# The mean layer's node work as one unrolled pipeline over blocks of 128 rows

## Chip, cores and metric

One core of one Trainium2 chip runs the kernel. The metric is the device time of one execution in microseconds (us). The engines are TensorE (PE in the profile, its weight loads PEld), VectorE (DVE), ScalarE (ACT), GpSimd (POOL) and SyncE (SP), which issues transfers.

## The reference

Four graph layers follow one another, each as `x = layernorm(x + layer(x))` on 2500 nodes with 256 features and 80000 edges. The layer whose node work is changed is the first, a mean over neighbours, and the work that is changed reaches into the first product of the second layer:

```python
sums   = segment_sum(x[src], dst)
counts = segment_sum(ones, dst)
aggr   = sums / maximum(counts, 1.0)[:, None]
out    = aggr @ W_l.T + x @ W_r.T + b_r
x      = (t - mean(t)) / sqrt(var(t) + eps)     # t = x + out
h      = x @ W_node.T + b_node                  # second layer, for its edges
```

## The kernel before, in words

The program is a chain of phases; each ends in a barrier of all engines and in a reset of its semaphores. Node data stay on chip: `xs` (the features) and `agg` (the neighbour sums, with the count in column 256) hold 2500 nodes as W = 20 blocks of 128 rows. `edges_mean` fills `agg`. `nodes_mean` and the `layernorm` and `project` that it calls do the node work, and write the table `h` to memory, one block of 128 rows and 128 KB per transfer. `edges_spline` then gathers from `h` for 80000 edges.

The node work is in three parts, each with a barrier at its end:

- **Product loop** (`nodes_mean`, L430 to L508), two blocks per round of a hardware loop. VectorE divides the sums of a block by the counts (L454, "the mean"). GpSimd copies the block of `xs` to `row` (L499). TensorE turns both with four transposes (L471), ScalarE copies the result on chip (L508), and TensorE multiplies by `wl` and `wr` (L478). VectorE adds the bias to `xs` (L457), adds the product (L446), and takes the statistics of the block (L448). At the end it clears all of `agg` (L461). TensorE turns block w+1 ahead of the product of block w.
- **Normalisation** (`layernorm`): VectorE makes mean and variance of all blocks (L532), ScalarE the root (L526), VectorE the reciprocal (L536) and 20 normalised blocks (L538).
- **Projection loop** (`project`): for each block GpSimd copies (L580), TensorE turns (L591), ScalarE copies (L563), TensorE multiplies by `wn` (L596), VectorE adds the bias into `made` (L571, "the table row"), SyncE stores it (L603). Here TensorE turns a block only after the product of the block before.

Inside a hardware loop the address of a block is a register value, so an engine also runs small register instructions ahead of such an operation. Each engine takes its instructions in the order of the program and waits at the one whose semaphore is not there.

Of the kernel before, what the change touches and what calls it, by code (L numbers as in the profile page):

```python
# [11 lines left out]
P = 128  # L12
N = 2500
E = 80000
D = 256
# [91 lines left out]
def col(t, i):  # L107
    return t[:, bass.DynSlice(i, 1)]
# [312 lines left out]
def nodes_mean(nc, k, sb, ps, sem):  # L421

    ctx = ExitStack()
    with ctx:
        def tmp(name, shape, dt=FP32):
            return ctx.enter_context(nc.sbuf_tensor(name, shape, dt))
        rc = tmp("n0_rc", [P, W])
        mean = tmp("n0_mean", [P, 2, D])
        row = tmp("n0_row", [P, 2, D])
        opT = tmp("n0_opT", [P, 2, 2 * DC, P])  # L430
        turn = [ctx.enter_context(nc.psum_tensor(f"n0_turn{b}", [P, 2 * DC, P], FP32)) for b in range(2)]
        prod = [ctx.enter_context(nc.psum_tensor(f"n0_prod{b}", [P, 512], FP32)) for b in range(2)]
        mean_ready, brought, turned, copied, multiplied, biased, xs_in, ch = (
            sem("n0_" + n) for n in ("mean_ready", "brought", "turned", "copied", "multiplied", "biased", "xs_in", "ch"))
        with nc.Block() as block:
            @block.vector
            def _(dve):
                link = Chain(dve, ch)
                V = nc.vector
                link(V.tensor_scalar(rc[:, :], k.agg[:, :, D], 1.0, None, ALU.max))  # L440
                link(V.reciprocal(rc[:, :], rc[:, :]))

                def take(w, b):
                    dve.wait_ge(biased, w + 1)
                    dve.wait_ge(multiplied, w + 1)
                    V.tensor_tensor(at(k.xs, w, D), at(k.xs, w, D), prod[b][:, 0:D], ALU.add).then_inc(xs_in, 1)  # L446
                    dve.wait_ge(xs_in, w + 1)
                    V.bn_stats(at(k.stats, w), at(k.xs, w, D))  # L448

                for i in rounds(dve, W // 2):  # L450
                    for b in range(2):
                        w = i * 2 + b
                        wait(dve, turned, w - 1)
                        V.tensor_scalar(mean[:, b, :], at(k.agg, w, D), col(rc, w), None, ALU.mult).then_inc(mean_ready, 1)  # L454

                        dve.wait_ge(brought, w + 1)
                        V.tensor_tensor(at(k.xs, w, D), at(k.xs, w, D), k.br[:, :], ALU.add).then_inc(biased, 1)  # L457
                        if not isinstance(i, int) or w >= 1:
                            take(w - 1, 1 - b)
                take(W - 1, 1)  # L460
# [1326 lines left out]
```

## Time and profile before

| what | value |
|---|---|
| time, median of 3 runs | 4841.8 us (4838.1 to 4844.78) |
| profiled execution: its time, its span | 4853.0 us, 4851.2 us |
| TensorE busy | 3928.9 us, 81% of the span |
| VectorE busy | 3321.0 us, 68% |
| GpSimd busy | 2642.1 us, 54% |
| ScalarE busy | 2048.3 us, 42% |
| the node work that is changed | from 896.8 us to 1037.8 us of the span |

The span runs from the first to the last instruction; the time adds what lies around it. The profiled execution is one of its own, beside the three timed ones. A share of busy time over the whole span mixes phases with different limits, so the rows further down are of this phase alone. Phases are apart by barriers: nothing of the next phase starts before the last engine has finished the one before.

### The profile page before, as it was taken

What the parts mean: (1) busy time and instruction counts of PE and PEld (TensorE: products, weight loads), DVE (VectorE), ACT (ScalarE), POOL (GpSimd) and SP (SyncE); (2) the same over time, 40 slices, a digit from 0 to 9 for tenths busy, and PEclk for the clock granted to TensorE, in tenths of its full rate; (3) what the DMA queues carried; (4) which work ended last, traced back from release to release, by engine and by line L of the source; (5) the groups of instructions that cost most, each with busy time, mean ns of one, the idle gap of its engine ahead of it and who ended that gap; (6) DMA issues with size and microseconds to landing.
All of it is one profiled execution on the core that took longest, in us unless ns stands there. A gap on an engine that the chain in (4) does not pass through costs nothing. (4 is left out here: it accounts for less than half of the span.)

```text
span 4851.2 us, 98647 instructions
## 1 busy us (share of the span) xinstructions
PE 3928.9 (81%) x19650; PEld 3239.7 (67%) x19651; DVE 3321.0 (68%) x10349; ACT 2048.3 (42%) x6323; POOL 2642.1 (54%) x2771
## 2 busy tenths in 40 slices
PE   4777777679999999968477777773599999999993
PEld 2444444458888888857355555552299999999993
DVE  3333333358888888878577777776488888888887
ACT  0000000112222222255688888887155555555552
POOL 5777777336666666610466766660144454454441
PEclk6666666789999999978799999996799999999996
DMA  4333333137777777700333333330266666666662
GB/s 134 105 105 105 105 105 105 38 115 211 211 213 213 212 211 213 213 5 0 90 96 98 98 95 94 99 90 1 81 171 172 171 171 169 174 171 171 173 171 66
DMA packets 356205, 635.33 MB, mean 131 GB/s; under 512 B 60374, under 2 KB 246622, under 8 KB 356070
## 3 DMA queue, kind: packets, MB, share of 16 engines
q0 software_dynamic: 149696, 437.90, 34.5%
q1 hardware_dynamic: 206373, 196.23, 12.1%
q14 instruction: 125, 1.02, 0.1%
q8 instruction: 11, 0.18, 0.0%
HBM read 620.83 MB, written 13.06 MB: 131 GB/s over the span
## 5 line engine op out<-in xcount | busy, mean ns | idle before, releaser
L369 DVE TENSOR_TENSOR agg<-agg,l_seg 128x257 f32 (+1 forms) x1332 | 555.2, 417 | 685.1 <-PE l_seg L417 544.5
L354 POOL DMA_INDIRECT l_rows<-p_table,l_idx x664 | 629.9, 949 | 650.7 <-ACT l_idx L345 546.4
L733 PE MATMUL l_prod<-we,l_attr 128*128 128x256 f32 x3984 | 924.1, 382 | 8.1 <-DMA l_attr<-in_ea 8.1
L354 POOL DMA_INDIRECT l_rows<-h_table,l_idx x664 | 683.8, 1030 | 352.5 <-ACT l_idx L345 241.5
L354 POOL DMA_INDIRECT l_rows<-x_table,l_idx x672 | 635.2, 945 | 373.5 <-ACT l_idx L345 197.0
L733 PEld LDWEIGHTS l_prod<-we,l_attr 128*128 128x128 f32 x3984 | 733.5, 190 | 98.6 <-DMA l_attr<-in_ea 8.5
L417 PE MATMUL l_seg<-l_rows,l_hot 128*128 128x257 f32 x1328 | 611.8, 609 | 225.7 <-DMA l_rows<-in_x,l_idx 210.8
L354 POOL DMA_INDIRECT l_rows<-in_x,l_idx x664 | 627.9, 946 | 219.1 <-issue 195.2
L417 PEld LDWEIGHTS l_seg<-l_rows,l_hot 128*128 128x128 f32 x1328 | 353.8, 294 | 483.4 <-issue 255.1
L1629 PE MATMUL l_p_core<-w,l_hidT 128*128 128x256 f32 x2656 | 626.9, 379 | 0.0
L1198 PE MATMUL l_seg<-l_scaled,l_hot 128*128 128x257 f32 x1344 | 410.0, 432 | 260.6 <-ACT l_scaled L1020 197.0
L345 ACT ACTIVATE l_idx<-src_t 128x2 int32 (+1 forms) x1339 | 258.8, 194 | 763.5 <-PE l_seg L417 758.0
L1629 PEld LDWEIGHTS l_p_core<-w,l_hidT 128*128 128x128 f32 x2656 | 504.4, 190 | 65.5
L675 ACT ACTIVATE l_high<-l_msg 128x512 fp32r<-128x512 f32 x332 | 209.3, 630 | 793.9 <-DVE l_msg L702 793.9
L361 DVE TENSOR_SCALAR l_hot<-iota,rel_t 128x128 fp32r<-128x128 f32 (+1 forms) x1992 | 520.6, 323 | 2.0 <-PEq L1735 0.8
L1198 PEld LDWEIGHTS l_seg<-l_scaled,l_hot 128*128 128x128 f32 x1344 | 248.6, 205 | 343.6 <-ACT l_scaled L1020 314.0
L1550 ACT ACTIVATE l_gate<-l_gsum 128x512 f32<-128x512 f32 x332 | 210.1, 633 | 552.7 <-DVE l_gsum L1586 552.7
L1075 DVE CUSTOM_DVE_ANT_0 l_junk<-l_rows,l_base 128x256 f32<-128x256 f32 x672 | 280.1, 417 | 102.0 <-PE l_base L1191 81.5
L696 DVE TENSOR_TENSOR l_edge<-l_prod,l_bias 128x512 f32<-128x512 f32 x332 | 229.5, 691 | 165.0 <-PE l_prod L733 165.0
L1020 ACT ACTIVATE l_scaled<-l_rows,l_fsrc 128x256 f32<-128x256 f32 x672 | 301.3, 497 | 0.0
L1562 DVE TENSOR_TENSOR l_stack<-l_attr,l_stack 64x256 fp32r<-64x256 f32 x333 | 140.7, 422 | 197.7 <-ACT l_stack L1531 197.7
L1610 PE MATMUL l_p_hid<-ident,l_rows 128*128 128x128 f32 x1328 | 254.4, 273 | 13.7 <-DMA l_rows<-p_table,l_idx 13.7
(309 smaller groups left out, 8090.8 us busy)
## 6 DMA issues: line engine op xcount, KB each, us to landing
l_attr<-in_ea SPq DMA_DIRECT2D x332, 384.0 KB
l_attr<-in_ea SPq DMA_DIRECT2D x666, 64.0 KB
l_rows<-x_table,l_idx POOLq DMA_INDIRECT x672, 2.8
l_rows<-in_x,l_idx POOLq DMA_INDIRECT x664
l_rows<-h_table,l_idx POOLq DMA_INDIRECT x664
l_rows<-p_table,l_idx POOLq DMA_INDIRECT x664
p_table<-n_made SPq DMA_DIRECT2D x20, 256.0 KB, 2.0
x_table<-xs SPq DMA_DIRECT2D x20, 128.5 KB
```

The costliest lines, as they stand in the source:

```text
L345: nc.scalar.activation(idx[:, j, :], table_cols(k.src_t, u), ACT.Copy).then_inc(idx_set, 1)
L354: nc.gpsimd.indirect_dma_start(rows[:, j, e, :], None, table, bass.IndirectOffsetOnAxis(idx[:, j, e:e + 1], 0)).then_inc(gathered[j], 16)
L361: last = nc.vector.tensor_scalar(hot[:, j, e, :], k.iota[:, :], col(k.rel_t, u * G + e), None, ALU.is_equal)
L369: nc.vector.tensor_tensor(at(k.agg, w, width), at(k.agg, w, width), seg[:, 0:width], ALU.add).then_inc(added, 1)
L417: last = nc.tensor.matmul(seg[j][:, 0:AW], hot[:, j, e, :], rows[:, j, e, :], start=(e == 0), stop=(e == G - 1))
L696: nc.vector.tensor_tensor(edge[:, j % 2, :, :], prod[j][:, :, :], bias[:, :, :], ALU.add).then_inc(edge_in, 1)
L733: last = mm(prod[j][:, e, :], attr[:, j, e, c, :], k.we[:, c, :], start=(c == 0), stop=(c == KC1 - 1))
L1020: nc.scalar.activation(scaled[:, j % 2, e, 0:D], rows[:, j, e, 0:D], ACT.Copy, scale=fsrc[:, j // HB, j % HB, e:e + 1]).then_inc(scaled_in, 1)
L1075: V.tensor_tensor_reduce(out=junk[:, j % 2, e, :], in0=rows[:, j, e, 0:D], in1=base[j % 2][:, e, 0:D], scale=1.0, scalar=0.0, op0=ALU.mult ...
L1198: last = mm(seg[j % 2][:, 0:AW], hot[:, j, e, :], scaled[:, j % 2, e, :], start=(e == 0), stop=(e == G - 1))
L1610: mm(p_hid[b][:, c, e * P:(e + 1) * P], rows[:, j, e, f], k.ident[:, :], is_transpose=True, start=(e == 0), stop=False)
L1629: last = mm(p_core[b][:, e, :], hidT[:, b, c, e, :], k.w2[:, c, :], start=False, stop=(e == G - 1 and c == DC - 1))
```

## The change

The three parts become one phase, `nodes_mean`, written out for the 20 blocks with no hardware loop and one barrier at the end. Each engine works on several blocks at a time: while TensorE multiplies block w, it also projects block w-2 and turns the normalised block w-1. Beside the order, these things change:

- TensorE reads `xs` itself (L495, L510), so GpSimd's 40 copies go. The bias `br` is added by GpSimd (L535) once the block is turned, and no longer by VectorE. GpSimd also clears `agg`, block by block (L536).
- Variance, root, reciprocal and normalised block are made per block (L463, L551, L467, L469), on one column each where it was all 20 at once. `eps` is added by ScalarE's root.
- The table row (L474) goes to one of four buffers, and waits for the store of the row four blocks before it.

```diff
--- before.py
+++ after.py
@@ -425,88 +425,142 @@
...
+        mv = tmp("n0_mv", [P, W, 2])
+        rstd = tmp("n0_rstd", [P, W])
+        eps = tmp("n0_eps", [P, 1])
         mean = tmp("n0_mean", [P, 2, D])
-        row = tmp("n0_row", [P, 2, D])
         opT = tmp("n0_opT", [P, 2, 2 * DC, P])
+        lnT = tmp("n0_lnT", [P, 2, DC, P])
+        made = tmp("n0_made", [P, 4, D])
         turn = [ctx.enter_context(nc.psum_tensor(f"n0_turn{b}", [P, 2 * DC, P], FP32)) for b in range(2)]
         prod = [ctx.enter_context(nc.psum_tensor(f"n0_prod{b}", [P, 512], FP32)) for b in range(2)]
-        mean_ready, brought, turned, copied, multiplied, biased, xs_in, ch = (
-            sem("n0_" + n) for n in ("mean_ready", "brought", "turned", "copied", "multiplied", "biased", "xs_in", "ch"))
+        lturn = [ctx.enter_context(nc.psum_tensor(f"n0_lturn{b}", [P, 4, P], FP32)) for b in range(2)]
+        lprod = [ctx.enter_context(nc.psum_tensor(f"n0_lprod{b}", [P, 512], FP32)) for b in range(2)]
+        (mean_ready, turned, copied, multiplied, biased, xs_in, stats_in, var_in, root_in, rec_in, normed, lturned, lcopied, lmult, made_in, ch) = (
+            sem("n0_" + n) for n in ("mean_ready", "turned", "copied", "multiplied", "biased", "xs_in", "stats_in", "var_in", "root_in",
+                                     "rec_in", "normed", "lturned", "lcopied", "lmult", "made_in", "ch"))
+        stored = [sem(f"n0_stored{b}") for b in range(4)]
         with nc.Block() as block:
             @block.vector
             def _(dve):
                 link = Chain(dve, ch)
                 V = nc.vector
+                V.memset(eps[:, :], LN_EPS)
                 link(V.tensor_scalar(rc[:, :], k.agg[:, :, D], 1.0, None, ALU.max))
                 link(V.reciprocal(rc[:, :], rc[:, :]))
 
-                def take(w, b):
+                def average(w):
+                    wait(dve, turned, w - 1)
+                    V.tensor_scalar(mean[:, w % 2, :], k.agg[:, w, 0:D], rc[:, w:w + 1], None, ALU.mult).then_inc(mean_ready, 1)
+
+                def take(w):
                     dve.wait_ge(biased, w + 1)
                     dve.wait_ge(multiplied, w + 1)
-                    V.tensor_tensor(at(k.xs, w, D), at(k.xs, w, D), prod[b][:, 0:D], ALU.add).then_inc(xs_in, 1)
+                    V.tensor_tensor(k.xs[:, w, 0:D], k.xs[:, w, 0:D], prod[w % 2][:, 0:D], ALU.add).then_inc(xs_in, 1)
                     dve.wait_ge(xs_in, w + 1)
-                    V.bn_stats(at(k.stats, w), at(k.xs, w, D))
-
...
-                link(V.memset(k.agg[:, :, :], 0.0))
+                    V.bn_stats(k.stats[:, w, :], k.xs[:, w, 0:D]).then_inc(stats_in, 1)
+                    dve.wait_ge(stats_in, w + 1)
+                    V.bn_aggr(mv[:, w, :], k.stats[:, w, :]).then_inc(var_in, 1)
+
+                def normalise(w):
+                    dve.wait_ge(root_in, w + 1)
+                    V.reciprocal(rstd[:, w:w + 1], rstd[:, w:w + 1]).then_inc(rec_in, 1)
+                    dve.wait_ge(rec_in, w + 1)
+                    V.tensor_scalar(k.xs[:, w, 0:D], k.xs[:, w, 0:D], mv[:, w, 0:1], rstd[:, w:w + 1], ALU.subtract, ALU.mult).then_inc(normed, 1)
+
+                def table_row(w):
+                    dve.wait_ge(lmult, w + 1)
+                    wait(dve, stored[w % 4], w // 4 * 16)
+                    V.tensor_tensor(made[:, w % 4, :], lprod[w % 2][:, 0:D], k.bn[:, :], ALU.add).then_inc(made_in, 1)
+
+                average(0)
+                average(1)
+                for w in range(W + 3):
+                    if w < W:
+                        take(w)
+                    if 3 <= w:
+                        table_row(w - 3)
+                    if w + 2 < W:
+                        average(w + 2)
+                    if w < W:
+                        normalise(w)
 
             @block.tensor
             def _(pe):
-                def turn_rows(w, b):
+                def turn_rows(w):
                     pe.wait_ge(mean_ready, w + 1)
-                    pe.wait_ge(brought, w + 1)
                     wait(pe, copied, w - 1)
-                    for n, rows in enumerate((mean, row)):
+                    for n, rows in enumerate((mean[:, w % 2, :], k.xs[:, w, 0:D])):
                         for c in range(DC):
-                            last = nc.tensor.transpose(turn[b][:, n * DC + c, :], rows[:, b, c * P:(c + 1) * P], k.ident[:, :])
+                            last = nc.tensor.transpose(turn[w % 2][:, n * DC + c, :], rows[:, c * P:(c + 1) * P], k.ident[:, :])
                     last.then_inc(turned, 1)
 
-                def multiply(w, b):
+                def multiply(w):
                     pe.wait_ge(copied, w + 1)
                     wait(pe, xs_in, w - 1)
                     for c in range(2 * DC):
-                        last = nc.tensor.matmul(prod[b][:, 0:D], opT[:, b, c, :], (k.wl if c < DC else k.wr)[:, c % DC, :],
+                        last = nc.tensor.matmul(prod[w % 2][:, 0:D], opT[:, w % 2, c, :], (k.wl if c < DC else k.wr)[:, c % DC, :],
                                                 start=(c == 0), stop=(c == 2 * DC - 1))
                     last.then_inc(multiplied, 1)
 
...
+                def turn_normed(w):
+                    pe.wait_ge(normed, w + 1)
+                    wait(pe, lcopied, w - 1)
+                    for c in range(DC):
+                        last = nc.tensor.transpose(lturn[w % 2][:, c, :], k.xs[:, w, c * P:(c + 1) * P], k.ident[:, :])
+                    last.then_inc(lturned, 1)
+
+                def project_row(w):
+                    pe.wait_ge(lcopied, w + 1)
+                    wait(pe, made_in, w - 1)
+                    for c in range(DC):
+                        last = nc.tensor.matmul(lprod[w % 2][:, 0:D], lnT[:, w % 2, c, :], k.wn[:, c, :], start=(c == 0), stop=(c == DC - 1))
+                    last.then_inc(lmult, 1)
+
+                turn_rows(0)
+                for w in range(W + 2):
+                    if w + 1 < W:
+                        turn_rows(w + 1)
+                    if w < W:
+                        multiply(w)
+                    if 2 <= w:
+                        project_row(w - 2)
+                    if 1 <= w <= W:
+                        turn_normed(w - 1)
 
             @block.gpsimd
             def _(pool):
-
-                for i in rounds(pool, W // 2):
-                    for b in range(2):
-                        w = i * 2 + b
-                        wait(pool, turned, w - 1)
-                        nc.gpsimd.tensor_copy(row[:, b, :], at(k.xs, w, D)).then_inc(brought, 1)
+                for w in range(W):
+                    pool.wait_ge(turned, w + 1)
+                    nc.gpsimd.tensor_tensor(k.xs[:, w, 0:D], k.xs[:, w, 0:D], k.br[:, :], ALU.add).then_inc(biased, 1)
+                    nc.gpsimd.memset(k.agg[:, w, :], 0.0)
 
             @block.scalar
             def _(act):
...
-        layernorm(nc, k, sem, "n0", k.wn, k.bn, D, k.h)
+                def copy_rows(w):
+                    act.wait_ge(turned, w + 1)
+                    wait(act, multiplied, w - 1)
+                    nc.scalar.activation(opT[:, w % 2, :, :], turn[w % 2][:, :, :], ACT.Copy).then_inc(copied, 1)
+
+                copy_rows(0)
+                for w in range(W + 1):
+                    if w + 1 < W:
+                        copy_rows(w + 1)
+                    if w < W:
+                        act.wait_ge(var_in, w + 1)
+                        nc.scalar.activation(rstd[:, w:w + 1], mv[:, w, 1:2], ACT.Sqrt, bias=eps[:, 0:1]).then_inc(root_in, 1)
+                    if 1 <= w:
+                        act.wait_ge(lturned, w)
+                        wait(act, lmult, w - 2)
+                        nc.scalar.activation(lnT[:, (w - 1) % 2, :, :], lturn[(w - 1) % 2][:, 0:DC, :], ACT.Copy).then_inc(lcopied, 1)
+
+            @block.sync
+            def _(sp):
+                for w in range(W):
+                    sp.wait_ge(made_in, w + 1)
+                    sp.dma_start(k.h[w * P:(w + 1) * P, :], made[:, w % 4, :]).then_inc(stored[w % 4], 16)
+                for b in range(4):
+                    sp.wait_ge(stored[b], W // 4 * 16)
```

VectorE's instructions in the product loop before, one round of two blocks (REGISTER_ALU and ISA rows are the register work; `n_` stands for the phase's buffers):

```order
L454 TENSOR_SCALAR n_mean<-agg,n_rc 128x256
L456 REGISTER_ALU
L457 REGISTER_ALU
L457 TENSOR_TENSOR xs<-xs,br 128x256
L446 ISA
L446 TENSOR_TENSOR xs<-xs,n_prod 128x256
L448 ISA
L448 BN_STATS stats<-xs 128x6
L454 ISA
L454 TENSOR_SCALAR n_mean<-agg,n_rc 128x256
```

And VectorE in the changed kernel, one block from the fourth block on, with the first rows of the next:

```order
L459 TENSOR_TENSOR xs<-xs,n_prod 128x256
L461 BN_STATS stats<-xs 128x6
L463 BN_AGGR n_mv<-stats 128x2
L474 TENSOR_TENSOR n_made<-n_lprod,bn 128x256
L454 TENSOR_SCALAR n_mean<-agg,n_rc 128x256
L467 RECIPROCAL n_rstd<-n_rstd 128x1
L469 TENSOR_SCALAR xs<-xs,n_mv,n_rstd 128x256
```

Between the statistics of a block and the mean of a later one, which were neighbours, now stand the variance (L463) and the table row of the block three before (L474). The reciprocal and the normalised block come behind the mean. The register rows are gone.

TensorE in the projection loop before, one block (`n_lturn` and `n_lprod` are the projection's buffers), and ahead of it the end of the product loop:

```order
L471 MATMUL n_turn<-ident,n_mean 128x128 x2
L471 MATMUL n_turn<-ident,n_row 128x128 x2
L478 MATMUL n_prod<-wl,n_opT 128x256 x2
L478 MATMUL n_prod<-wr,n_opT 128x256 x2
L478 MATMUL n_prod<-wl,n_opT 128x256 x2
L478 MATMUL n_prod<-wr,n_opT 128x256 x2
L435 UNCONDITIONAL_BRANCH
L582 UNCONDITIONAL_BRANCH
L591 MATMUL n_lturn<-ident,n_lrow 128x128 x2
L596 MATMUL n_lprod<-wn,n_lnT 128x256 x2
```

And TensorE in the changed kernel, one block in the middle and the start of the next:

```order
L495 MATMUL n_turn<-ident,n_mean 128x128 x2
L495 MATMUL n_turn<-ident,xs 128x128 x2
L502 MATMUL n_prod<-wl,n_opT 128x256 x2
L502 MATMUL n_prod<-wr,n_opT 128x256 x2
L517 MATMUL n_lprod<-wn,n_lnT 128x256 x2
L510 MATMUL n_lturn<-ident,xs 128x128 x2
L495 MATMUL n_turn<-ident,n_mean 128x128 x2
```

The projection's product and transposes (L517, L510) now stand between the product of one block (L502) and the transposes of the next one's mean (L495), behind which the next product is queued.

## Rows read from the trace of the kernel before

**Rows 1.** Stretches: length; busy PE, PEld, DVE, ACT, POOL; clock; DMA share; GB/s

```profile
896.80:979.50 82.70, 50.24 (x240) 38.55 (x240) 30.36 (x82) 11.94 (x20) 7.94 (x20) 0.96 0.00 0
...
985.30:994.50 9.20, 0.00 (x0) 0.00 (x0) 8.44 (x42) 1.50 (x2) 0.00 (x0) 0.50 0.00 0
994.50:1034.90 40.40, 30.11 (x120) 20.84 (x120) 8.27 (x20) 7.67 (x20) 7.96 (x20) 0.90 0.18 62
1200.00:1500.00 300.00, 300.00 (x1555) 264.16 (x1554) 254.59 (x584) 70.36 (x195) 200.19 (x195) 1.00 0.76 212
```

**Rows 2.** Timeline, one block of the product loop: start us, us, engine, line, operation [idle before]

```profile
970.34 0.44 PE L471 MATMUL n_turn<-ident,n_mean 128*128 128x128 f32 x2 [1.72 <-DVE n_mean L454]
...
970.83 1.03 PE L478 MATMUL n_prod<-wl,n_opT 128*128 128x256 f32 x4
...
971.70 1.03 PE L478 MATMUL n_prod<-wr,n_opT 128*128 128x256 f32 x4
973.06 0.42 DVE L446 TENSOR_TENSOR xs<-xs,n_prod 128x256 f32 x1 [2.45 <-PE n_prod L478]
973.63 0.43 DVE L448 BATCH_NORM_STATS2 stats<-xs  x1
973.97 0.34 DVE L454 TENSOR_SCALAR n_mean<-agg,n_rc 128x256 f32 x1
...
974.37 0.44 PE L471 MATMUL n_turn<-ident,n_mean 128*128 128x128 f32 x2 [1.64 <-DVE n_mean L454]
```

**Rows 3.** Timeline, the product loop's last block, outside the loop

```profile
977.45 1.03 PE L478 MATMUL n_prod<-wr,n_opT 128*128 128x256 f32 x4
978.59 0.42 DVE L446 TENSOR_TENSOR xs<-xs,n_prod 128x256 f32<-128x256 f32 x1 [0.74 <-PE n_prod L478]
979.04 0.43 DVE L448 BATCH_NORM_STATS2 stats<-xs 128x6 f32<-128x256 f32 x1
980.49 4.34 DVE L461 MEMSET agg<- 128x5140 f32 x1 [1.02 <-issue]
```

**Rows 4.** Timeline, the normalisation stage

```profile
985.32 1.28 ACT L526 ACT_TABLE_LOAD   x1 [9.67 <-PEq L435]
985.36 1.43 DVE L532 BATCH_NORM_AGGREGATE n_mv<-stats 128x2 f32<-128x6 f32 x20 [0.53 <-PEq L435]
...
987.03 0.22 ACT L526 ACTIVATE n_rstd<-n_rstd 128x20 f32<-128x20 f32 x1 [0.43 <-DVE n_rstd L534]
987.36 0.28 DVE L536 RECIPROCAL n_rstd<-n_rstd 128x20 f32<-128x20 f32 x1 [0.35 <-ACT n_rstd L526]
987.67 6.55 DVE L538 TENSOR_SCALAR xs<-xs,n_mv,n_rstd 128x256 f32<-128x256 f32 x20
```

**Rows 5.** Timeline, one block of the projection loop

```profile
1014.34 0.38 PE L591 MATMUL n_lturn<-ident,n_lrow 128*128 128x128 f32 x2
...
1014.75 0.38 ACT L563 ACTIVATE n_lnT<-n_lturn 128x256 f32<-128x256 f32 x1 [1.44 <-PE n_lturn L591]
...
1015.19 1.13 PE L596 MATMUL n_lprod<-wn,n_lnT 128*128 128x256 f32 x4 [0.47 <-ACT n_lnT L563]
...
1016.47 0.42 DVE L571 TENSOR_TENSOR n_made<-n_lprod,bn 128x256 f32 x1 [1.40 <-PE n_lprod L596]
```

**Rows 6.** Timeline, the last table row and the next stage's first instruction

```profile
1034.70 0.42 DVE L571 TENSOR_TENSOR n_made<-n_lprod,bn 128x256 f32 x1 [1.40 <-PE n_lprod L596]
...
1037.78 0.39 ACT L345 ACTIVATE l_idx<-src_t 128x2 int32<-128x2 int32 x3 [4.41 <-PEq L1735]
```

**Rows 7.** Timeline, VectorE in the product loop's first block

```profile
897.83 0.42 DVE L457 TENSOR_TENSOR xs<-xs,br 128x256 f32<-128x256 f32 x1
...
898.17 0.35 DVE L454 TENSOR_SCALAR n_mean<-agg,n_rc 128x256 f32<-128x256 f32 x1
...
903.67 0.42 DVE L446 TENSOR_TENSOR xs<-xs,n_prod 128x256 f32<-128x256 f32 x1 [4.83 <-PE n_prod L478]
```

**Rows 8.** GpSimd's copies in the next layer's node stage: duration ns min/median/max

```profile
L783 POOL COPY n_row<-agg x20: 388/402/1837, 2076.2 to 2255.8; 128x256 f32 x18, 128x256 f32<-128x256 f32 x2
```

More of the change, by code:

```diff
@@ L445, in take @@
                     dve.wait_ge(multiplied, w + 1)
-                    V.tensor_tensor(at(k.xs, w, D), at(k.xs, w, D), prod[b][:, 0:D], ALU.add).then_inc(xs_in, 1)
+                    V.tensor_tensor(k.xs[:, w, 0:D], k.xs[:, w, 0:D], prod[w % 2][:, 0:D], ALU.add).then_inc(xs_in, 1)
                     dve.wait_ge(xs_in, w + 1)
-                    V.bn_stats(at(k.stats, w), at(k.xs, w, D))
-                for i in rounds(dve, W // 2):
-                    for b in range(2):
-                        w = i * 2 + b
[L453 to L459, printed above, removed]
@@ L460, in _ @@
-                take(W - 1, 1)
-                link(V.memset(k.agg[:, :, :], 0.0))
+                    V.bn_stats(k.stats[:, w, :], k.xs[:, w, 0:D]).then_inc(stats_in, 1)
[6 more added lines that the diff above has]
+                    V.tensor_scalar(k.xs[:, w, 0:D], k.xs[:, w, 0:D], mv[:, w, 0:1], rstd[:, w:w + 1], ALU.subtract, ALU.mult).then_inc(normed, 1)
@@ L477, in multiply @@
                     for c in range(2 * DC):
-                        last = nc.tensor.matmul(prod[b][:, 0:D], opT[:, b, c, :], (k.wl if c < DC else k.wr)[:, c % DC, :],
+                        last = nc.tensor.matmul(prod[w % 2][:, 0:D], opT[:, w % 2, c, :], (k.wl if c < DC else k.wr)[:, c % DC, :],
                                                 start=(c == 0), stop=(c == 2 * DC - 1))
                     last.then_inc(multiplied, 1)
-                turn_rows(0, 0)
-                for i in rounds(pe, W // 2 - 1):
-                    for b in range(2):
-                        w = i * 2 + b
-                        turn_rows(w + 1, 1 - b)
-                        multiply(w, b)
@@ L488, in _ @@
-                turn_rows(W - 1, 1)
-                multiply(W - 2, 0)
-                multiply(W - 1, 1)
+                def turn_normed(w):
[10 more added lines that the diff above has]
+                    last.then_inc(lmult, 1)
@@ L492, in _ @@
+                turn_rows(0)
[8 more added lines that the diff above has]
+                        turn_normed(w - 1)
             @block.gpsimd
             def _(pool):
-                for i in rounds(pool, W // 2):
-                    for b in range(2):
-                        w = i * 2 + b
-                        wait(pool, turned, w - 1)
-                        nc.gpsimd.tensor_copy(row[:, b, :], at(k.xs, w, D)).then_inc(brought, 1)
+                for w in range(W):
+                    pool.wait_ge(turned, w + 1)
+                    nc.gpsimd.tensor_tensor(k.xs[:, w, 0:D], k.xs[:, w, 0:D], k.br[:, :], ALU.add).then_inc(biased, 1)
+                    nc.gpsimd.memset(k.agg[:, w, :], 0.0)
@@ L501, in _ @@
             @block.scalar
             def _(act):
-                for i in rounds(act, W // 2):
-                    for b in range(2):
-                        w = i * 2 + b
-                        act.wait_ge(turned, w + 1)
-                        wait(act, multiplied, w - 1)
-                        nc.scalar.activation(opT[:, b, :, :], turn[b][:, :, :], ACT.Copy).then_inc(copied, 1)
-        layernorm(nc, k, sem, "n0", k.wn, k.bn, D, k.h)
+                def copy_rows(w):
+                    act.wait_ge(turned, w + 1)
+                    wait(act, multiplied, w - 1)
+                    nc.scalar.activation(opT[:, w % 2, :, :], turn[w % 2][:, :, :], ACT.Copy).then_inc(copied, 1)
```

## Prediction

> **What bounds the kernel now.** I read the stretches of this phase first [rows 1], for how much of the span the change can reach. The product loop takes 82.7 us, the normalisation 9.2 us, the projection loop 40.4 us. With the clearing between the first two and the end of the phase it is 141 us, from 896.8 to 1037.8 us [rows 1, 6]. In the product loop TensorE is busy for 50.2 of 82.7 us and VectorE for 30.4 us, so no engine is full: the loop is bound by a chain through both. In the normalisation TensorE does nothing, and the clock is at its lower level (0.50). The last of these rows is a stretch of the phase behind: TensorE busy for 300 of 300 us. The barrier lets it start when this phase is over, so a phase that ends earlier moves all the rest forward whole. What the change saves in these 141 us is therefore saved in the time.
>
> Then I read one block in the timeline [rows 2], for the chain. TensorE turns a block at 970.34, multiplies at 970.83 and 971.70, and is done 2.39 us after it began. VectorE adds the product at 973.06, takes statistics at 973.63, makes the mean of a later block at 973.97, and TensorE turns that one at 974.37. Here one trip is 4.03 us, and 20 of them fill the stretch (82.7 / 20 = 4.1). TensorE is idle for 1.64 us ahead of the last row, "<-DVE n_mean": it is in order, and the next product stands behind transposes that wait for VectorE. The projection loop shows the same in another form: a product at 1015.19, its table row at 1016.47, and waits for ScalarE's copies between [rows 5].
>
> **The change, part by part.** I forecast the new phase from its start and compare its end with the old one.
>
> *Start.* Both kernels make reciprocals and two means, turn two blocks and multiply the first at the low clock. The first product is added at 903.67 [rows 7]. The bias add that leaves VectorE here lies in its idle time. I keep 903.7.
>
> *The new round.* The chain is the same as in rows 2, since the mean of block w+2 still stands behind the add of block w, and TensorE's transposes and the next product behind that mean. Its terms are:
> - TensorE, transposes and product of a block: 2.39 us [rows 2].
> - End of product to the add: outside a hardware loop 977.45 + 1.03 to 978.59, 0.11 us [rows 3]. In the loop it was 0.33 us (972.73 to 973.06), with register instructions between [rows 2]. The new code has none, so 0.11.
> - Add to statistics: 0.45 us outside the loop [rows 3], 0.57 in it [rows 2].
> - Statistics to variance: this wait is new, and no row shows it. Lower bound: an instruction that waits for nothing follows the statistics after 0.34 us [rows 2]. Upper bound: the in-loop wait between two VectorE steps, 0.57. It is the same kind of step as add to statistics, and the durations are equal (0.42 and 0.43), so 0.45.
> - Variance of one block: 1.43 / 20 = 0.07 us [rows 4], and 0.2 if a short instruction alone costs as much as a root (0.22) [rows 4].
> - Table row: an add of this shape occupies VectorE for 0.34 us (897.83 to 898.17) before the next may start [rows 7]. Its own product was made a round earlier, and its buffer was stored four rounds earlier, so it waits for nothing.
> - Mean to transposes: 0.40 us [rows 2].
>
> Sum: 2.39 + 0.11 + 0.45 + 0.45 + 0.07 + 0.34 + 0.40 = 4.21 us. A round without a table row is 3.87. So the round gets a little longer than the 4.03 to 4.1 of before: the loop's register work that goes (0.34 us) pays for most of what VectorE gets.
>
> *What hides in it.* TensorE now also projects (0.87, the spacing of two such products in rows 2) and turns the normalised block (half of the 0.49 between 970.34 and 970.83). With its own 0.49 + 1.74 it has 3.3 us of work in 4.21. The projection lies exactly in the gap in which it waited for the mean, so it costs nothing as long as its operands are there. They are: the normalised block needs add to variance (0.90), then about 0.2, root to reciprocal 0.33, reciprocal to block 0.31 [rows 4] and 0.40 to TensorE, 2.1 us from the add, and TensorE comes to it a round later. If that cover were gone, each round would cost up to 1.1 us more. ScalarE has 0.60 (its copy of four turned tiles, estimated as 11.94 / 20 from rows 1), 0.22 and 0.38 us per block [rows 4, 5]. Its copy of the normalised block is queued behind the root, which waits for the variance, but the product that needs it is most of a round away. The table load (1.28 us [rows 4]) falls behind the first two copies, where ScalarE waits anyway. The reciprocal and the normalised block stand behind the mean, in VectorE's wait for the next product (over 2 us).
>
> *GpSimd.* Its add and its clearing of 257 columns have no row. Below: its copy of such a block, 0.40 us. Above: that copy when it was held up, 1.84 us [rows 8], for each of the two, 3.7 us together. Both ends are under 4.21, and the add has a whole round until it is needed. I take about 1 us for the pair, by the undisturbed copy, and nothing on the path.
>
> The Trainium skill has a price for that add: "GPSIMD Engine Reference", section 3.1, gives about 2.6 cycles per element for an add of two inputs, an estimate of 0.55 us for 256 columns at 1.2 GHz. No run so far shows it, and by it the sum would be the same.
>
> *Removed.* Two barriers, the clearing (4.34 us [rows 3]), the normalisation by itself, 40 copies on GpSimd, and a restart of TensorE at the low clock. They need no price of their own, since I take the end of the old phase from its rows.
>
> *Stores.* The 20 transfers stay, spread over the phase. Only the last one's end is waited for, as before.
>
> *Sum.* From 903.67: three rounds without a table row, 3 x 3.87 = 11.6. Then 15 rounds of 4.21 = 63.2, up to block 18 at 978.4. The last product waits for no mean: it follows the product of block 18 (1.74), a projection (0.87) and a pair of transposes (0.22), 2.8 us. So the last add is at 981.3. Tail: add to root 1.1; ScalarE's copy of block 18 behind the root, 0.1, and 0.44 until its product [rows 5]; that product 0.87; then transposes, copy, product and table row of block 19, 0.41 + 0.44 + 1.28 = 2.13 [rows 5]. That is 4.6 us, and the last table row is at 985.9. From there to the next phase it was 3.08 us [rows 6], and stays so: 989.0. Before it was 1037.8: **48.8 us less**. The profiled execution took 4853.0 us, so 4804.2 for one like it. It lay 11.2 us above the median of the runs shown, and 4841.8 - 48.8 gives **4793.0**.
>
> *Bounds.* High: every chained step as in the loop, 0.12 + 0.12 + 0.22 more, and a variance of 0.2, together 0.59 per round, 18 rounds, +10.6 us: 4803.6. Low: the variance waits only 0.34, and the start is 0.3 us quicker, 18 x 0.11 + 0.3 = 2.3 us less: 4790.7. The three runs of before lie within 7 us, which adds 3.5 on each side: about 4787 to 4807.
>
> **The rivals.**
> - *The root's trip gets into the chain.* If the mean waited for the normalised block of this round, or TensorE's transposes of it came late, a round would grow by the trip of 0.2 + 0.33 + 0.31 + 0.40 = 1.24 us: 19 x 1.24 = 23.6, 4816.6. For it: TensorE, ScalarE and VectorE are all in order and each holds several blocks. Against: in VectorE's rows the mean stands ahead of the reciprocal, and TensorE asks for the block a round later. 5 in 100.
> - *VectorE and GpSimd in each other's way.* GpSimd's copy takes 0.40 us in most blocks of the next layer's node stage, and up to 1.84 us in others [rows 8], where VectorE is at long work. Turned round, the mean would wait for GpSimd's add or clearing in each round: 1.84 - 0.40 = 1.44, x 18 = 26, 4819. Against: GpSimd starts when the transposes end, 0.7 us into the round, and a pair of about 1 us is done before VectorE's add at 2.5 us. It reaches the mean (at 3.8) only if the pair takes over 3.1 us. 5 in 100. The Trainium skill, "SBUF — State Buffer", section "Who interferes with whom", says that a VectorE instruction with two inputs on chip and a GpSimd instruction that reads there exclude each other. By that rule VectorE's adds here, with one input from PSUM, would be free of it; the trace agrees as far as it goes, with 0.40 and 1.84 us.
> - *GpSimd becomes the bound, and the kernel gets slower.* The mechanism is the add and clearing on GpSimd alone: every product's add waits for them. Above 4.21 us for the pair each further us costs 20 us. At 4.21 + 48.8 / 20 = 6.65 us nothing is left of the gain, and at 7.5 us the kernel takes 4841.8 + 17 = 4859. For it: the pair has no row. Against: it would have to be nearly twice the held-up bound. 1 in 100.
> - *The clock.* TensorE waits about 0.9 of 4.21 us in each round. If its clock fell to 0.50, its 2.39 us would double: 18 x 2.39 = 43 us, 4836. Against: the product loop ran at 0.96 with longer waits [rows 1]. 1 in 100.
> - *Something smaller that the rows don't show*, between the high bound and 4815, such as the store of a row that holds its buffer: 6 in 100.
>
> **How the numbers follow.** The forecast with its bounds has 82 in 100. 5, 5, 1, 1 and 6 are the others. Below 4787 there is little to find (a round cannot lose more than its chained waits). The range 4785 to 4808 holds about 82 in 100. A change of 0.2% is 9.7 us, about what a measurement of this kernel can tell from none. All but the third rival and part of the fourth stay more than that below 4841.8: faster 0.97, same 0.02, slower 0.01.
>
> **What would show it.** The phase should take 92 us, from its first VectorE instruction to the next phase's first. The add of the product (L459) should come every 4.2 us, the idle time of TensorE ahead of the mean's transposes (L495) should be about 0.9 us, and the projection's product (L517) should follow the main product with no wait. Clock 1.00 from about 904 us to the end of the phase. GpSimd's two instructions should end ahead of L459. The next phase should last as long as before. I am wrong if the round is over 4.7 us, if the idle time ahead of L495 is laid to GpSimd, or if the next phases take back what this one gives.

## The result: slower by 0.3%, and the profile after

| | before | after |
|---|---|---|
| median of 20 interleaved runs | 4838.6 us | 4859.9 us |
| lowest to highest | 4831.0 to 4853.6 us | 4840.1 to 4870.5 us |
| profiled execution | 4853.0 us | 4846.9 us |

The ratio is 1.0034, 95% interval 1.0022 to 1.0047. The forecast was 4793.0 us, in a range of 4785 to 4808 us. It missed by 67 us, and on the wrong side.

The stretches of the profile after, one row for each phase: length; busy PE, PEld, DVE, ACT, POOL; clock; DMA share; GB/s. In order they are the mean layer's nodes, the spline layer's edges, its nodes, the edges of the third layer (`edges_ball`), that layer's nodes with the last layer's edges, and the end:

```profile
899.90:991.70 91.80, 71.53 (x360) 58.40 (x360) 43.14 (x144) 24.68 (x62) 18.59 (x40) 0.97 0.09 29
991.70:2030.10 1038.40, 1029.43 (x5312) 905.71 (x5312) 870.48 (x1994) 240.36 (x664) 684.27 (x664) 0.99 0.74 210
2030.10:2268.00 237.90, 151.98 (x680) 126.44 (x680) 194.18 (x193) 135.81 (x243) 9.79 (x20) 0.87 0.05 11
2268.00:3289.60 1021.60, 675.74 (x3364) 543.22 (x3364) 682.08 (x4055) 789.23 (x3062) 635.19 (x672) 0.90 0.32 88
3289.60:4774.30 1484.70, 1348.65 (x8540) 1230.56 (x8540) 1148.82 (x2681) 793.54 (x1977) 637.74 (x684) 0.96 0.52 150
4774.30:4845.10 70.80, 0.00 (x0) 0.00 (x0) 57.82 (x205) 1.41 (x3) 0.00 (x0) 0.50 0.11 36
```

The same stretches of the profile before, cut at the first VectorE instruction of each phase:

```profile
896.80:1037.80 141.00, 80.35 (x360) 59.39 (x360) 51.63 (x146) 21.14 (x43) 15.89 (x40) 0.90 0.05 19
1037.80:2076.20 1038.40, 1029.05 (x5312) 905.15 (x5312) 871.32 (x1994) 240.41 (x664) 683.85 (x665) 0.99 0.75 210
2076.20:2335.80 259.60, 176.16 (x680) 145.60 (x680) 194.72 (x194) 134.21 (x243) 17.96 (x20) 0.76 0.05 10
2335.80:3293.60 957.80, 668.05 (x3364) 535.21 (x3364) 677.54 (x4054) 789.08 (x3062) 635.20 (x672) 0.92 0.35 93
3293.60:4777.90 1484.30, 1348.28 (x8540) 1230.24 (x8540) 1148.93 (x2681) 793.63 (x1977) 637.81 (x684) 0.96 0.53 150
4777.90:4851.20 73.30, 0.00 (x0) 0.00 (x0) 57.88 (x205) 1.44 (x3) 0.00 (x0) 0.50 0.10 35
```

Row by row: the changed phase takes 91.8 us for 141.0, **49.2 less**. The spline layer's edges take 1038.4 in both. Its node phase takes 21.7 less, which can't be put down to the change: two profiles of one and the same kernel (a_long and a_long_again, below) have 261.2 and 239.9 us for this phase, and the executions took 4784.2 and 4762.6 us. Over all the kernels here it takes from 238 to 261 us, and is most of the spread of the runs. And the edges of the third layer, two phases behind the change, take **63.8 more**. No line of that phase was changed: VectorE executes 4055 instructions for 4054, with the same busy time within 1%.

*The changed phase.* One block in the timeline, which answers to [rows 2] and [rows 5] (start us, us, engine, line, operation [idle before <-releaser]):

```profile
925.74 0.42 DVE L459 TENSOR_TENSOR xs<-xs,n_prod 128x256 f32<-128x256 f32 x1 [2.03 <-PE n_prod L502]
926.19 0.43 DVE L461 BATCH_NORM_STATS2 stats<-xs 128x6 f32<-128x256 f32 x1
...
926.65 0.18 DVE L463 BATCH_NORM_AGGREGATE n_mv<-stats 128x2 f32<-128x6 f32 x1
926.75 0.39 DVE L474 TENSOR_TENSOR n_made<-n_lprod,bn 128x256 f32<-128x256 f32 x1
...
927.06 0.35 DVE L454 TENSOR_SCALAR n_mean<-agg,n_rc 128x256 f32<-128x256 f32 x1
...
927.46 0.44 PE L495 MATMUL n_turn<-ident,n_mean 128*128 128x128 f32 x2 [0.75 <-DVE n_mean L454]
...
928.20 0.64 POOL L535 TENSOR_TENSOR xs<-xs,br 128x256 f32<-128x256 f32 x1 [3.33 <-PE n_turn L495]
...
928.78 0.31 POOL L536 MEMSET agg<- 128x257 f32 x1
...
929.95 0.42 DVE L459 TENSOR_TENSOR xs<-xs,n_prod 128x256 f32<-128x256 f32 x1 [2.02 <-PE n_prod L502]
```

The round is 929.95 - 925.74 = 4.21 us, term by term as forecast, and TensorE is idle for 0.75 us in it, for VectorE's mean and not for GpSimd.

*The third layer's edges.* In `edges_ball` VectorE runs a hardware loop of 16 pairs of tiles per turn, 20 turns. Waits of VectorE, TensorE and ScalarE in the loop of the kernel before (waiter, line, releaser: us in total, times, longest):

```profile
PE l_seg L1198 <- DVE agg L369: 63.6, 33, 3.4
DVE l_gap L1094 <- issue: 56.2, 19, 3.4
ACT l_hotT L1013 <- PE l_turn L1182: 50.2, 29, 3.2
DVE l_junk L1075 <- issue: 4.0, 12, 2.0
```

And of the kernel after, where the lines lie 54 further down:

```profile
PE l_seg L1252 <- DVE agg L369: 116.4, 40, 6.2
ACT l_hotT L1067 <- PE l_turn L1236: 105.4, 29, 6.0
DVE l_gap L1148 <- issue: 57.9, 19, 3.3
DVE l_junk L1129 <- issue: 47.5, 21, 2.9
```

"Issue" is time in which VectorE waited for nothing that the profile shows. Before, it happens once per turn, at the loop's first operation (`l_gap`), for 3.0 us. After, there is a second stall in each turn, at `l_junk`: 47.5 us for 4.0. TensorE and ScalarE then wait 53 and 55 us more for VectorE's results. VectorE's timeline at a loop head after:

```profile
2601.91 0.17 DVE L1185 TENSOR_SCALAR l_z<-l_sn 128x8 f32<-128x8 f32 x1
2605.08 0.17 DVE L1148 SCALAR_TENSOR_TENSOR l_gap<-l_dot,l_rows 128x8 f32<-128x8 f32 x1 [3.00 <-issue]
2607.73 0.42 DVE L1129 CUSTOM_DVE_ANT_0 l_junk<-l_rows,l_base 128x256 f32<-128x256 f32 x1 [2.48 <-issue]
```

and before:

```profile
2610.62 0.17 DVE L1131 TENSOR_SCALAR l_z<-l_sn 128x8 f32<-128x8 f32 x1
2613.66 0.17 DVE L1094 SCALAR_TENSOR_TENSOR l_gap<-l_dot,l_rows 128x8 f32<-128x8 f32 x1 [2.88 <-issue]
2614.02 0.42 DVE L1075 CUSTOM_DVE_ANT_0 l_junk<-l_rows,l_base 128x256 f32<-128x256 f32 x1 [0.18 <-PE l_base L1191]
```

The queue that brings instructions explains the pair. In the loop before it moved (packets, MB):

```profile
q14 instruction: 104, 0.85, 0.3%
```

and in the loop after:

```profile
q14 instruction: 121, 0.99, 0.3%
```

That is five packets a turn before and six after, of 8192 bytes each. A second queue (q8) brings packets of 16384 bytes, 3 or 4 of them in the whole phase in either kernel, so it has no part in the difference. With its register, wait and branch records VectorE executes 405 instructions in a turn. The packets of one turn, set against VectorE's records in the trace (how many instructions behind the loop head VectorE was when the packet came, and us from the head; the two clocks of the trace were aligned with one constant for all kernels, some 0.6 us; it shifts every entry alike, by up to 7 instructions, and leaves the distances between kernels as they are):

```
before  0 (-0.8)   19 (1.7)  108 (11.2)  235 (24.5)  361 (37.2)             turn 44.1 us
after   0 (-2.0)    0 (-0.7)   3 (1.8)    21 (4.3)   152 (18.0)  286 (31.3)  turn 47.6 us
```

In running code a packet comes every 126 to 134 instructions in these two rows. Before, VectorE jumps back, waits 3 us until the packet with the head is there (-0.8), and has the next one (1.7) long before it needs it. After, it runs three instructions and stands still again until the next packet (1.8) has come; so it does in all 19 turns looked at. The packet behind that of the head comes 2.5 us after it in both kernels. Before, VectorE is still in the head's packet then; after, it has used that up.

### The profile page after: what moved, and what is told of

Same layout as the page of the kernel before. It is cut to its first block and busy times, and to the rows that moved or that the text cites. A ratio compares the mean times of both kernels' runs of the same rounds, so it can differ in the third digit from the quotient of the medians.

```text
span 4845.1 us, 98265 instructions
## 1 busy us (share of the span) xinstructions
PE 3906.5 (81%) x19650; PEld 3230.4 (67%) x19651; DVE 3316.2 (68%) x10347; ACT 2053.5 (42%) x6342; POOL 2637.6 (54%) x2771
```

## The experiments

All were run in five rounds beside the kernel before, which the ratios go by. The edits that say "n clearings" put this in VectorE's program ahead of the loop, in `edges_ball`. 8 of them take 0.3 us, 84 take 2.7 us and 128 take 4 us, ahead of what is counted as the edge phase here:

```diff
             @block.vector
             def _(dve):
+                for n in range(8):
+                    nc.vector.memset(junk[:, 0, 0, n:n + 1], 0.0)
                 nc.vector.memset(x_low[:, :, AW:].bitcast(FP32), 0.0)
```

The runs of before on the same chip had medians from 4837 to 4844 us. The clearings compute nothing that is used; they only move what stands behind them in VectorE's code. All kernels compute the whole reference. "Edges" below is the third layer's edge phase in the profiled execution.

| kernel | clearings | edges, us | second stall | packets a turn | median, us | ratio to before |
|---|---|---|---|---|---|---|
| before | 0 | 957.8 | no | 5 | 4838.6 | |
| b_pad56 | 56 | 963.0 | no | 5 | 4847.0 | 1.0023 (1.0010 to 1.0035) |
| b_pad64 | 64 | 961.5 | no | 5 | 4846.8 | 1.0021 (1.0010 to 1.0033) |
| b_pad84 | 84 | 1023.7 | yes | 6 | 4904.0 | 1.0127 (1.0106 to 1.0148) |
| after | 0 | 1021.6 | yes | 6 | 4859.9 | 1.0034 (1.0022 to 1.0047) |
| a_act8 | 8, ScalarE | 1030.1 | yes | 6 | 4841.8 | 1.0002 (0.9987 to 1.0017) |
| a_pad8 | 8 | 962.5 | no | 5 | 4799.6 | 0.9916 (0.9895 to 0.9937) |
| a_pad128 | 128 | 1023.5 | yes | 6 | 4849.5 | 1.0024 (1.0010 to 1.0039) |
| a_pad200 | 200 | 959.6 | no | 5 | 4815.5 | 0.9948 (0.9930 to 0.9966) |

**Take the stall away: 8 clearings in after.**

> The changed kernel with eight clears at the same place. Theory A: both stalls go, 58 + 46 us of them and some 18 us that followed from them, so the phase falls from 1022 to about 895 us, and the kernel to about 4735 us (4855 less 120). Rival B: no change, 4840 to 4870 us. Rival C: the second stall goes and the first stays, about 4795 us.

The second stall was gone and the phase back at 962.5 us. The waits of its loop:

```profile
DVE l_gap L1150 <- issue: 59.4, 19, 3.4
...
DVE l_junk L1131 <- issue: 6.1, 21, 2.2
```

The first stall stays (59.4 us), the second is 6.1 us for 47.5. This is the outcome of rival C; that both stalls go, which theory A has, did not happen. The time fell to 0.9916 of before, 51 to 30 us less. The gain of 48.8 us that was forecast lies in that interval, near its end: the medians are 38 us apart, 4837.3 and 4799.6, with three runs at 4785 to 4790 us and three at 4809 to 4812. The changed phase took 92.5 us here, and the edges 4.7 us more than the 957.8 of before.

**The same with 200.**

> The changed kernel with 200 clears, 256 places behind the kernel before. Theory A with blocks of 256 instructions: the loop lies within its blocks as in the kernel before, one stall per turn, phase 958 us plus what 200 clears cost (about 12 us at 0.06 us each), so about 4838 - 49 + 12 = 4800 us. If the blocks have another size, the number of stalls differs. Rival B: 4852 to 4882 us.

One stall a turn, 959.6 us: that many clearings work too, so their number need not be small. The forecast came from blocks of 256 instructions; packets of 128 give the same here. The median of 4815.5 us is 15 above the number expected, for clearings of 6 us; two runs lie at 4794 and four at 4815 to 4819.

**Make the stall in before: 56 clearings.** Listed side by side, the loop of VectorE stands 56 instructions further on in the kernel after.

> The kernel before with 56 tiny clears on VectorE ahead of the third edge phase (the ball layer), nothing else changed; 56 is by how many places the change moves VectorE's code of that phase's loop. Theory A (the change's loss is where VectorE's loop lies in its instruction stream): the loop gets the changed kernel's two stalls per turn, 3.0 us ahead of l_gap and some 2.4 us ahead of the first l_junk, so the phase grows by about 64 us, from 958 to about 1020 us, and the kernel takes about 4900 us. Rival B (the loss comes from another engine's moved code, TensorE's by 161 places, ScalarE's by 38, or from the state the new node phase leaves behind): one stall per turn as before, and no change beyond the 3 us that the clears cost, about 4842 us.

This missed: no second stall, five packets, as rival B has it. Either the place was not the cause, or 56 was not the whole shift. The list does not hold every instruction that VectorE executes, waits above all.

**64 clearings.**

> The kernel before with 64 such clears: eight more than the run beside it. Theory A: the loop's first instruction now lies behind the boundary, its 385 instructions lie in two blocks of code, both stalls go, and the phase shrinks by at least 19 x 3.0 = 57 us against the kernel before, to about 890 us; kernel about 4775 us. Rival B: as before plus 3.5 us. Rival C (the stall at the loop's head is the price of any backward branch): one stall per turn stays, about 4842 us.

Still one stall, as rival C has it. That both stalls would go was wrong here too. The medians of this run and the last lie 10 us above before with clearings of 2 us, which no run explains. But the packets of these runs gave the missing distance, since each packet in mid-loop tells where the code is cut:

```
b_pad56  0 (-1.0)   18 (1.6)   51 (5.4)   181 (18.9)  309 (31.8)
b_pad64  0 (-0.8)   19 (1.8)   43 (4.8)   176 (18.6)  304 (31.2)
a_pad8   0 (-0.7)   20 (2.0)  141 (15.5)  278 (29.0)  402 (41.3)
```

If a packet is 128 instructions of 64 bytes: in after the cut lies 3 instructions behind the head (there VectorE stood still). In a_pad8 the code is 8 further on, so the cut lies 128 + 3 - 8 = 123 behind the head, and the packet was seen at 141: it comes about 20 instructions late. With the same 20 taken off, the first cut lies 88 behind the head in before, 31 in b_pad56, 23 in b_pad64. Thus before starts its loop about 40 or 41 instructions into a packet, after 125, and the shift is about 84.

The trace has the shift in a second way. VectorE's records of the changed part, from its first instruction to the next phase's, are 346 before. Without what its loops repeat (8 x 22 and 9 x 8 records) they are 98. After, with no loop, they are 184. So the code behind them moved by 86.

**84 clearings.**

> Before, with 84 small clearings ahead of the third layer's loop in VectorE's program (node phase as before). Theory A, place in the code: instructions come in packets of 128. In the kernel after, each turn of the loop (405 instructions) starts 3 instructions ahead of the end of a packet: VectorE jumps there, waits for that packet, runs 3 instructions and waits again. From where the packets arrive in the turns of the profiles, the loop starts 41 places into a packet before and 125 after, 84 further on. So 84 clearings put the loop of before where it is after: a second stall of 2.3 to 2.5 us in each of the 20 turns, third instruction from its head, six packets a turn and not five, and an edge phase of 1015 to 1025 us where it was 958 to 963. Time 4837 + 60 = about 4895 (4875 to 4910). Theory B, the stall comes from the new node phase or its timing and not from the place: one stall a turn, five packets, edge phase about 960, time about 4845.

```profile
DVE l_gap L1096 <- issue: 58.2, 19, 3.3
DVE l_junk L1077 <- issue: 51.9, 41, 2.5
```

The second stall is there, in a kernel whose node phase is the old one (142.0 us in its profile): edges 1023.7 us, six packets a turn, and 4904.0 us against about 4895 expected. One detail is off by two: VectorE stands still after five instructions of the turn and not after three, and 84 is 2 short of 86. So neither the new node phase nor its timing is needed. Where VectorE's loop lies in its code is enough.

**A whole packet further: 128 clearings in after.**

> After, with 128 small clearings where 8 took the second stall away. Theory A (packets of 128 instructions): 128 places are one whole packet, so the loop starts again 3 instructions ahead of a packet's end, and the second stall is back in each turn: edge phase 1015 to 1025 us, six packets a turn, time about that of after plus the clearings (some 6 us), 4850 to 4875. Rival A2 (blocks of 256 instructions matter): half a block off, no second stall, edge phase about 962, time about 4805. Theory B (any clearing in front of the loop takes the stall away, by delay or otherwise): no second stall, about 4805.

```profile
DVE l_gap L1150 <- issue: 57.8, 19, 3.4
DVE l_junk L1131 <- issue: 47.7, 21, 2.6
```

The stall came back, again after three instructions. This refutes that any clearing ahead of the loop takes it away, and agrees with a period of 128: 8 and 200 (72 beyond 128) take it away, 0 and 128 don't. The Trainium skill, "Runtime: NRT & Kernel Launch", section "Instruction fetch mechanics", says that a taken branch to code outside the window of two blocks forces a fetch, and gives 256 instructions for a block. The stall at each jump back agrees (3.0 us). By blocks of 256 the head of a_pad128 would lie 131 instructions ahead of a block's end and have no second stall; the run decides for 128.

The number of packets follows from the place as well. From 39 instructions into a packet (125 - 86), 405 instructions reach into four packets, from 125 into five, and five and six were brought in a turn, one more each. The starts of the other kernels are 95, 103 and 123 (56, 64 and 84 clearings in before), 5 and 69 (8 and 200 in after): by them four, four, five, four and four, and each again has one more in the table.

**Control: 8 copies on ScalarE.**

```diff
+                for n in range(8):
+                    nc.scalar.activation(scaled[:, 0, 0, n:n + 1], k.xs[:, 0, n:n + 1], ACT.Copy)
                 act.wait_ge(x_split, 1)
```

> After, with 8 small copies on ScalarE, and none on VectorE, ahead of the third layer's loop. Theory A: only VectorE's loop is fetched anew in each turn, and its place does not move, so both stalls stay: edge phase 1015 to 1025 us, time 4850 to 4870. Theory B (a short delay of the phase, or any edit to the program, takes the second stall away): edge phase about 962, time about 4800.

Both stalls stayed (58.2 and 48.7 us), six packets a turn, edges 1030.1 us. Its median, 4841.8 us, lies 8 us below the interval expected, with runs from 4833.8 to 4874.1: of 12, nine were at 4842.4 or below. The runs of after lay in two such groups, 8 at 4840 to 4847 and 12 at 4855 to 4870, in other shares. The means of these groups are 21 us apart, about as far as the two lengths of the spline node phase in the kernels with the new node phase: 238 to 240 us in some profiles (without the clearings), 261 in others. So the time alone says little here; the stalls and the packets in the trace decide. The same groups mean that the 0.34% of the result is what this share of runs gave: with the stall in place the change is between 0.1% slower (the lower group, 4843 us) and 0.5% (the upper, 4864).

**Half the jumps: VectorE's loop written out for 32 pairs.** This and the next two kernels are after with the 8 clearings.

```diff
-                for u, i, j, h, p in ticks(dve):
+                def long_ticks():
+                    for j in range(RB):
+                        yield j, 0, j, j // HB, j % HB
+                    with dve.Fori(0, (BALL_PAIRS // RB - 1) // 2) as i2:
+                        for s in range(2):
+                            i = i2 * 2 + (1 + s)
+                            for j in range(RB):
+                                yield i * RB + j, i, j, i * NH + j // HB, j % HB
...
+                for u, i, j, h, p in long_ticks():
```

> After with the 8 clearings, and VectorE's loop of the third layer's edges written out for 32 pairs per turn, where the other engines keep 16: 10 jumps back where there were 20. If the first stall (about 3 us at each loop head) is the jump to code that has to be fetched again, ten of them go: edge phase 962 - 10 x 3 = about 932 us, time about 4800 - 30 = 4770 (4750 to 4790). If what costs is the code that streams through, whether by a jump or in a row, the phase stays at 962 or gets longer, and the time stays near 4800.

```profile
DVE l_gap L1150 <- issue: 27.8, 10, 3.3
DVE l_junk L1131 <- issue: 3.7, 10, 1.8
```

Ten stalls where there were 19, 27.8 us for 59.4, and edges 937.3 us for 962.5 (about 932 expected). The time was 4762.0 us (about 4770 expected), 0.9841 (0.9819 to 0.9864) of before. Halving the jumps halves the stall time, while the packets fall only from 103 to 83: what costs is the jump, and code that streams through in a row shows no stall.

**The chain of the round.** The kernel of the last run, with this in the changed phase:

```diff
-                    if 3 <= w:
-                        table_row(w - 3)
                     if w + 2 < W:
                         average(w + 2)
+                    if 3 <= w:
+                        table_row(w - 3)
```

> The kernel with the long loop of 32 pairs, and in the changed phase VectorE's table row of block w-3 behind the mean of block w+2 where it stood ahead of it. If my chain of the round is right (add, statistics, variance, table row, mean, transposes), the row leaves it: the round goes from 4.21 to 3.87 us, the idle time of TensorE ahead of the mean's transposes from 0.75 to about 0.4 us, the phase from 91.7 to about 91.7 - 15 x 0.34 = 86.6 us, and the time by 5 us, 4762 to about 4757. Rival: the round is bound elsewhere (TensorE's own 3.3 us with its small waits), and nothing moves: 91.7 us and 4762. The edge phase of the third layer should stay at 937 us in both, since the order of two instructions moves no code behind them.

```profile
925.15 0.42 DVE L459 TENSOR_TENSOR xs<-xs,n_prod 128x256 f32<-128x256 f32 x1 [1.69 <-PE n_prod L502]
...
926.54 0.44 PE L495 MATMUL n_turn<-ident,n_mean 128*128 128x128 f32 x2 [0.42 <-DVE n_mean L454]
...
929.03 0.42 DVE L459 TENSOR_TENSOR xs<-xs,n_prod 128x256 f32<-128x256 f32 x1 [1.69 <-PE n_prod L502]
```

The round is 3.88 us, TensorE's idle time 0.42, the phase 86.2 us for 91.6: the chain as I drew it sets the round. The time was 4757.5 us (4754.6 to 4759.6), 0.9824 (0.9804 to 0.9843) of before, the best of all.

> The kernel with the long loop again, on the same chip and in the same rounds, so that the moved table row is compared at equal conditions: time about 4762 to 4780, phase 91.7 us, edge phase of the third layer 937 us.

In the same rounds the kernel without that edit took 4778.8 us (4762.6 to 4790.5), phase 91.4 us, edges 932.8. The 21 us between the medians are not the edit's: its phase is worth 5.2. Of the five runs without it three lie 14 us and more above the other two, as the upper group of after does; of the five with it none does. The two profiles compared, 4755.9 and 4762.6 us, are 6.7 apart, with 239.5 and 239.9 us in the spline node phase.

## Why the prediction was wrong

- **The start** was 1.1 us quicker: first add 5.75 us into the phase (905.63 - 899.88), where I kept 6.85 [rows 7]. The bias add that left VectorE did not lie in idle time alone, as I wrote: one stood between the first two means. Before they took from 897.56 to 898.52, after 0.61 us together. The rest of the 1.1 is not divided.
- **The round**: 4.21 us forecast, 4.21 to 4.23 measured, and 3.89 for the first three (3.87). Statistics to variance 0.46 (0.45), variance to the next instruction 0.10 (0.07), table row 0.31 (0.34), mean to transposes 0.40 (0.40). Moving the row out of the chain took 0.33 us off.
- **What hides**: TensorE idle 0.75 us (about 0.9), clock 1.00 from 905 to 985 us. None of the rivals about the root's trip, the clock or a store came. The third rival's 4859 us is as good as the 4859.9 measured, by chance: it is GpSimd's time, and GpSimd was far from it.
- **GpSimd**: the add of 256 columns takes 0.63 to 0.73 us, the clearing of 257 takes 0.31, together 0.99 (about 1). The estimate of 0.55 for the add, from the Trainium skill, "GPSIMD Engine Reference", section 3.1, is a fifth below the median of 0.68. GpSimd's two were done by 929.09, 0.86 us ahead of VectorE's add.
- **The tail**: last add to last table row 4.75 us (4.6), then 3.4 to the next phase (3.1).
- **The phase**: 91.8 us (92). 49.2 us saved (48.8).
- **The step that failed** is in "What bounds the kernel now": "a phase that ends earlier moves all the rest forward whole. What the change saves in these 141 us is therefore saved in the time." A barrier keeps the work of phases apart, but it doesn't keep their code apart. The new phase has 86 more VectorE instructions than the old one, and all code behind it moved. The third layer's loop, 405 instructions fetched anew at each turn, came to start 3 instructions ahead of a packet's end: 47.5 us of stalls for 4.0, and 63.8 us in the phase. So the term that I had at nothing, without a row for it, was what the change does to the phases behind it. 4838.6 - 49 + 64 is 4854, and 4859.9 was measured; the difference is inside the spread of the spline node phase.
- **The chances**: none of my rivals lay outside the changed phase. 0.97 for faster gave nothing to the case that my own last sentence names as a sign of being wrong, that the next phases take it back. That is what happened.

It could have been seen. Before the change the trace has 19 stalls of 3 us at the head of this loop and five packets of instructions a turn. Whoever sees that a loop is fetched anew in each turn has to ask where it will lie after the change.

What stays open: the stalls themselves account for 43.5 + 1.7 of the 63.8 us; the rest, about 1 us a turn, goes with the longer waits of TensorE and ScalarE, but no run divides it. TensorE's clock is one candidate. Over this phase 0.92 or 0.93 was granted in the kernels with one stall a turn, 0.89 or 0.90 in those with two, and 0.95 in a_long with half as many; TensorE was busy for 669.6 us in b_pad64 and 688.5 in b_pad84.

At what distance between the head and the cut the second stall sets in was not tested: 3 and 5 instructions have it, the next row is b_pad64 with 25 (5 + 84 - 64). Every start with the second stall also reaches into a fifth packet, so a loop that does this with its head further from the cut was not seen. Why the loops of TensorE (309 records a turn beside its matmuls) and ScalarE (264) are not fetched in each turn, as it seems from the packets, was not tested either. Nor was what puts the spline node phase into one or the other rhythm. In the long one GpSimd is busy for 18.0 us and the clock is 0.76 (a_long), in the short one 9.8 us and 0.87 (a_long_again).

## What to carry to other kernels

An edit that changes how many instructions an engine has moves every later loop of that engine. Look in the trace for waits on "issue" at a loop's first operations and for packets on the instruction queue: a loop that shows them in each turn pays for every jump back, and paid twice here when its head lay just ahead of a packet's end. What helped here was more work per turn, and a few idle instructions ahead of the loop. An experiment that compares two kernels over it must hold the loop's place fixed, or it measures the place too.

## What the runs showed of the hardware

- VectorE's instructions came in packets of 8192 bytes, one for 126 to 134 instructions in running code. With 128 instructions more ahead of the loop the second stall was back at the same instruction (a_pad128).
- VectorE's loop of 405 instructions was fetched in every turn: a stall of 3.0 us at the jump back, and one of 2.2 to 2.5 us more when the head lay 3 or 5 instructions ahead of a packet's end (after, b_pad84). With 25 or more (b_pad64) the second stall doesn't show.
- Moving a loop by 84 small instructions, which take 2.7 us themselves, costs 62 us, 1.3% of this kernel (b_pad84).
- With the loop twice as long (10 jumps for 20) 31.6 us of the stalls at its head went, and the phase got shorter by 25 to 30 us (a_long, a_long_again).
